# The first stage of a graph and attention network: ring of four x tiles, and the mixing matrix by plain fp32 products

**Trace summary.** One profiled execution on the slowest core, in us unless ns is written; L12 is line 12 of the kernel. 1 busy time (PEld: TensorE's weight loads), 2 busy tenths in 40 slices (PEclk: granted clock), 3 DMA queues, 4 the chain that ended last, 5 costly groups with the idle time before them and its releaser, 6 DMA issues.

```text
span 1698.1 us, 19668 instructions
## 1 busy us (share of the span) xinstructions
PE 1502.5 (88%) x7209; PEld 1201.1 (71%) x7209; DVE 880.7 (52%) x1634; ACT 518.9 (31%) x1083; POOL 325.9 (19%) x223
## 2 busy tenths in 40 slices
PE   2789996899999596498999998899799999999997
PEld 2577775578778574388887876777477778788885
DVE  5622344786524423647442247659666633256654
ACT  2322214671101122323213322347444453311110
POOL 4000002001100122435011221011410124034233
PEclk9899999999999698599999999999799999899999
DMA  5000264001003644301210012100000003011101
GB/s 160 27 16 0 91 211 162 1 25 63 26 24 118 216 124 133 102 0 44 70 59 26 25 58 78 42 27 1 0 1 1 25 1 102 10 38 50 37 25 61
DMA packets 53233, 96.82 MB, mean 57 GB/s; under 512 B 5461, under 2 KB 13705, under 8 KB 52880
## 3 DMA queue, kind: packets, MB, share of 16 engines
q1 hardware_dynamic: 49536, 88.47, 16.0%
q0 software_dynamic: 3600, 7.03, 1.5%
HBM read 69.37 MB, written 26.11 MB: 56 GB/s over the span
## 4 chain that ended last, share of the span: by engine, by line
PE 69%; DVE 16%; DMA 6%; ACT 4%; issue 4%; SPq 0%; DVEq 0%; ACTq 0%; POOLq 0%
PE PS L2471 14%; PE PS L2472 14%; PE PS L2473 14%; PE PS L3080 4%; PE PS L2732 3%; PE PS L2733 3%; PE PS L2669 2%; PE PS L2891 2%; PE PS L2908 2%; PE PS L2746 2%; PE PS L2747 2%; DVE chmax L2360 1%; DMA x_mix<-xq 1%; PE PS L3059 1%; DVE LNS L1651 1%
## 5 line engine op out<-in xcount | busy, mean ns | idle before, releaser
L3080 PE MATMUL PS<-P,VX 125*128 125x250 f32 (+3 forms) x352 | 126.1, 441 | 0.0
L2360 DVE TENSOR_REDUCE chmax<-PS 125x1 f32<-125x500 f32 (+2 forms) x144 | 76.0, 547 | 58.5 <-PE PS L3013 30.2
L1613 ACT ACTIVATE P<-PS 125x250 f32<-125x250 f32 (+3 forms) x176 | 73.7, 431 | 96.7 <-PE PS L3069 56.9
L3013 PE MATMUL PS<-KA,QA 128*125 128x500 f32 (+2 forms) x144 | 75.1, 551 | 10.3 <-DVE chmax L2360 4.5
L2746 PE MATMUL PS<-y_hi,AT 125*125 125x512 f32 x200 | 81.5, 407 | 2.4 <-DVE y_lo L2288 2.4
L942 POOL TENSOR_TENSOR WA_hi<-WA_was,zero 128x2048 fp32r<-128x2048 f32 x6 | 22.2, 3705 | 305.7 <-PE PS L2669 107.1
L2747 PE MATMUL PS<-y_lo,AT 125*125 125x512 f32 x200 | 80.4, 402 | 0.0
L3059 PE MATMUL PS<-QA,KA 128*125 128x250 f32 (+1 forms) x176 | 77.7, 441 | 2.0 <-ACT P L1613 2.0
L1394 ACT ACTIVATE hE_was<-PS,cols 128x500 f32<-128x500 f32 (+1 forms) x48 | 29.3, 610 | 160.7 <-PE PS L2473 160.7
L2034 DVE SCALAR_TENSOR_TENSOR acc<-PS,gate,acc 125x512 f32<-125x512 f32 x70 | 52.6, 751 | 42.0 <-PE PS L2473 41.8
L1187 ACT ACTIVATE LNS<-LNS 125x1 f32<-125x1 f32 x50 | 10.1, 203 | 199.9 <-DVE LNS L1653 199.9
(11 more groups left out here) (509 smaller groups left out, 4309.1 us busy)
## 6 DMA issues: line engine op xcount, KB each, us to landing
mW_was<-in_L_ffn_W_dram SPq DMA_DIRECT2D x16, 512.0 KB, 4.0
x_t<-in_x_dram SPq DMA_DIRECT2D x20, 250.0 KB
y_slots<-ysl SPq DMA_DIRECT2D x17, 256.0 KB, 2.0
W2all<-in_L_ffn_W_dram SPq DMA_DIRECT2D x8, 512.0 KB
W1all<-in_L_ffn_W_dram SPq DMA_DIRECT2D x8, 512.0 KB
x_mixed<-x_t SPq DMA_DIRECT2D x10, 250.0 KB
x_rows<-xnS SPq DMA_DIRECT2D x10, 250.0 KB
x_two<-X SPq DMA_DIRECT2D x10, 250.0 KB
```

The lines of the kernel that those rows point to most:

```text
L1613: drain(act.activation(P[g % NP][:, off:w], bank(key)[0:TILE, off:w], ACT.Exp), key)
L2360: ins = dve.tensor_reduce(chmax[:, a, i, q:q + 1], bank(key)[0:TILE, 0:piece_width(i, q)], AX_X, ALU.max)
L3013: ins = pe.matmul(o[:, 0:even_w], QA[:, h, blk(i, TILE)], KA[:, h, 500 * q:500 * q + even_w], start=True, stop=not diagonal)
L3080: ins = pe.matmul(o[:, off:w], VX[:, b, j, DH * a:DH * a + 2 * DH], P[g % NP][:, off:w], start=(j == 0), stop=(j == last_key(c)))
```

**Old kernel.**

| what | value |
|---|---|
| median of three runs | 1701.73 us |
| the profiled execution, and its span | 1699.8 us, 1698.1 us |
| busy: TensorE / VectorE / ScalarE / GpSimd | 1502.5 / 880.7 / 518.9 / 325.9 us |
| mean granted clock of TensorE | 0.946 |
| first x tile in VectorE (statistics, 0.70 us) | 8.46 us |
| `xnf` norm; `xn_hi`; `xn_lo`; one eviction `_lo` | 0.56; 0.64; 0.69; 0.6 us |
| `mi` products: first matmul to last | 45.50 to about 59 us |
| `g` products: first matmul to `G_hi` | 67.05 to 78.41 us |
| first matmul of `k_block(0)` | 86.30 us |
| TensorE busy in 0-10, 20-30, 60-70, 100-110 us | 0.00, 2.80, 2.95, 10.00 us |
| granted clock in 50-60, 60-70, 70-80, 80-90 us | 1.00, 0.60, 0.89, 0.83 |

**Task.**

```python
xn = _layernorm(x, axis=-1)                      # x: (1250, 512) fp32
x = x + _L0_gnn_ref(xn, ...) + _L0_mix_ref(xn[None], Wq, Wk, Wv, W1, W2)[0]

def _L0_mix_ref(x, Wq, Wk, Wv, W1, W2):
    q = x @ Wq.T
    k = x @ Wk.T
    v = x @ Wv.T
    q = softmax(q, axis=-1) * dim ** (-0.5)
    k = softmax(k, axis=-2)
    context = einsum('bnd,bne->bde', k, v)
    x = einsum('bnd,bde->bne', q, context) + x
    return x @ W1.T @ W2.T + x
```

**Change tried.**

- Four x tiles (`x4_`) make the ring of the first stage. The first four, Wk, W2 and W1 are issued at the start; Wv, Wq and the small vectors later, the vectors last.
- A row tile is normalised straight into `xn.lo32`, the place of its low half. ScalarE rounds it to `xn.hi`; VectorE makes the low halves of all ten tiles later, in three portions between the maxima of the first k block.
- W1, W2 and Wv are used whole in fp32. An `mi` block is four plain fp32 matmuls and one of ident with ident that adds the 1; ScalarE copies it to `MIf` and then rounds it to `MI.hi`, and VectorE makes `MI.lo` out of PSUM. A `g` block is four plain fp32 matmuls of `Wvp.lo32` and `MIf`.
- GpSimd's splits of W1 and Wv are gone. The vectors' transpose is the last piece of WORK.

```diff
-        WORK = [("wt", w, ib) for w in ("k", "2") for ib in range(FB)] + [("vec",)]
+        WORK = [("wt", w, ib) for w in ("k", "2") for ib in range(FB)]
         WORK += [("mi", b) for b in range(FB)] + [("g", b) for b in range(FB)]
-        WORK += [("wt", "q", ib) for ib in range(FB)]
+        WORK += [("wt", "q", ib) for ib in range(FB)] + [("vec",)]
...
-            load_x(("x", 0), xin, 0)
-            load_x(("x", 1), xin, 1)
+            load_first(0)
+            load_first(1)
             sp.dma_start(rawk[:], natural(L0_mix_Wk)).then_inc(rawk_in, 16)
+            load_first(2)
+            load_first(3)
+            sp.dma_start(raw2[:], natural(L0_mix_W2)).then_inc(raw2_in, 16)
+            sp.dma_start(W1p.lo32[:], natural(L0_mix_W1)).then_inc(unit_in[0], 16)
...
-            for i in range(2, NT):
-
-                sp.wait_ge(ln_xnf, i - 1)
-                load_x(("x", i), xin, i)
-                if i == 2:
-                    sp.dma_start(W1p.lo32[:], natural(L0_mix_W1)).then_inc(unit_in[0], 16)
-                    sp.dma_start(raw2[:], natural(L0_mix_W2)).then_inc(raw2_in, 16)
-                elif i == 3:
+            for i in range(WIDE, NT):
+
+                sp.wait_ge(ln_xnf, i - WIDE + 1)
+                load_first(i)
+                if i == WIDE + 1:
                     sp.dma_start(Wvp.lo32[:], natural(L0_mix_Wv)).then_inc(unit_in[1], 16)
-                elif i == 4:
-                    load_vectors()
-                elif i == 5:
+                elif i == WIDE + 3:
                     sp.dma_start(rawq[:], natural(L0_mix_Wq)).then_inc(rawq_in, 16)
+            load_vectors()
...
-            split("W1")
-            split("Wv")
...
-                    hi(key, {"k": WA, "2": W2T, "q": WB}[w].hi[:, ib, :], bank(key))
+                    if w == "2":
+                        completed(act, key)
+                        drain(act.activation(W2T.lo32[:, ib, :], bank(key), ACT.Copy), key)
+                    else:
+                        hi(key, {"k": WA, "q": WB}[w].hi[:, ib, :], bank(key))
                 elif key[0] == "mi":
                     b = key[1]
-                    act.wait_ge(mi_sum, b + 1)
-                    act.activation(MI.hi[:, b, :], MI.lo32[:, b, :], ACT.Copy).then_inc(mi_hi, 1)
+                    completed(act, key)
+                    act.activation(MIf[:, b, :], bank(key), ACT.Copy).then_inc(mi_whole, 1)
+                    hi(key, MI.hi[:, b, :], bank(key))
...
-                    completed(dve, key)
-                    drain(dve.tensor_copy(MI.lo32[:, b, :], bank(key)), key)
-                    carried(dve, key)
-                    sl = slice(b * 128, (b + 1) * 128)
-                    dve.tensor_tensor(MI.lo32[:, b, sl], MI.lo32[:, b, sl], ident[:], ALU.add).then_inc(mi_sum, 1)
-                    dve.wait_ge(mi_hi, b + 1)
-                    dve.tensor_tensor(MI.lo[:, b, :], MI.lo32[:, b, :], MI.hi32[:, b, :], ALU.subtract)\
-                        .then_inc(mi_ready, 1)
+                    lo(key, MI.lo[:, b, :], bank(key), MI.hi32[:, b, :])
...
-                    if i >= 2:
-                        completed(dve, ("xt", 0, i - 2))
-                        dve.wait_ge(ln_lo, i - 1)
-                    ln_norm(0, i, xt_[i % 2][:], xnf[i % 2][:])
-                    dve.wait_ge(ln_hi, i + 1)
-                    dve.tensor_tensor(xn.lo[:, i, :], xnf[i % 2][:], xn.hi32[:, i, :], ALU.subtract)\
-                        .then_inc(ln_lo, 1)
+                    ln_norm(0, i, x4_[i % WIDE][:], xn.lo32[:, i, :])
...
-            k_maxs(0)
+            dve.wait_ge(ln_hi, NT)
+
+            def rows_low(tiles):
+                for i in tiles:
+                    dve.tensor_tensor(xn.lo[:, i, :], xn.lo32[:, i, :], xn.hi32[:, i, :], ALU.subtract).then_inc(ln_lo, 1)
+
+            k_maxs(0, rows_low)
...
-                    product(key, opened(key), [(of(W1p, al, jb, blk(key[1])), of(W2T, al, jb, al)) for jb in range(FB)])
+                    o = opened(key)
+                    for jb in range(FB):
+                        ins = pe.matmul(o, W1p.lo32[:, jb, blk(key[1])], W2T.lo32[:, jb, :], start=(jb == 0),
+                                        stop=(jb == FB - 1), skip_group_check=True)
+                        if jb == 0:
+                            pe.matmul(o[:, blk(key[1])], ident[:], ident[:], start=False, stop=False,
+                                      skip_group_check=True)
+                    done(ins, key)
...
-                    product(key, opened(key), [(of(Wvp, al, eb, blk(key[1])), of(MI, al, eb, al)) for eb in range(FB)])
+                    o = opened(key)
+                    for eb in range(FB):
+                        ins = pe.matmul(o, Wvp.lo32[:, eb, blk(key[1])], MIf[:, eb, :], start=(eb == 0),
+                                        stop=(eb == FB - 1))
+                    done(ins, key)
```

More of the change, by code:

```diff
@@ L113, in build @@
         T0 = S[4] + 32768
-        xt_ = [at(f"x_t{r}", [125, D], F32, T0 + 2048 * r) for r in range(2)]
-        xnf = [at(f"xnf{r}", [125, D], F32, T0 + 4096 + 2048 * r) for r in range(2)]
+        x4_ = [at(f"x_t{r}", [125, D], F32, T0 + 2048 * r) for r in range(WIDE)]
+        xt_ = x4_[0:2]
+        MIf = at("MIf", [128, FB, D], F32, A0)
         bl2B = at("bl2B", [125, D], F32, T0 + 4096)
@@ L321, in build @@
         ln_lo = sem("ln_lo")
-        mi_sum, mi_hi, mi_ready = sem("mi_sum"), sem("mi_hi"), sem("mi_ready")
+        mi_whole = sem("mi_whole")
         k_max = sem("k_max")
@@ L466, in build @@
         UNITS += [("aWv", 1), ("aWq", 0), ("aWk", 1)]
-        WIDE_STAGES = ["xn", "xm0", "xa3", "xm1"]
+        WIDE_STAGES = ["x", "xn", "xm0", "xa3", "xm1"]
         X_LOADS = ["x", "xmix", "xr2", "xq", "xa3", "xm1"]
@@ L658, in build @@
             landed[region] += 16
-            unit_no[name] = (region, landed[region], sum(u != "Wqk1" for u in unit_no) + 1)
+            unit_no[name] = (region, landed[region], sum(u not in ("W1", "Wv", "Wqk1") for u in unit_no) + 1)
         def unit_pair(name):
@@ L681, in load_x, with load_first @@
                 sp.dma_start(xt_[r][:], view[i]).then_inc(x_in[r], 16)
-            load_x(("x", 0), xin, 0)
-            load_x(("x", 1), xin, 1)
+            def load_first(i):
+                r, n = x_no[("x", i)]
+                sp.dma_start(x4_[r][:], xin[i]).then_inc(x_in[r], 16)
+            load_first(0)
+            load_first(1)
             sp.dma_start(rawk[:], natural(L0_mix_Wk)).then_inc(rawk_in, 16)
+            load_first(2)
+            load_first(3)
+            sp.dma_start(raw2[:], natural(L0_mix_W2)).then_inc(raw2_in, 16)
+            sp.dma_start(W1p.lo32[:], natural(L0_mix_W1)).then_inc(unit_in[0], 16)
             def load_vectors():
@@ L754, in _ @@
             completed(sp, ("xt", 0, NT - 1))
-            sp.wait_ge(ln_lo, NT)
+            sp.wait_ge(ln_xnf, NT)
             sp.dma_start(bl2B[:], row(L0_gnn_bl2)).then_inc(row_in, 16)
@@ L1212, in _ @@
                     act.wait_ge(ln_xnf, i + 1)
-                    act.activation(xn.hi[:, i, :], xnf[i % 2][:], ACT.Copy).then_inc(ln_hi, 1)
+                    act.activation(xn.hi[:, i, :], xn.lo32[:, i, :], ACT.Copy).then_inc(ln_hi, 1)
                 if i >= 1:
@@ L1669, in work_lo @@
                     _, w, ib = key
-                    W = {"k": WA, "2": W2T, "q": WB}[w]
-                    lo(key, W.lo[:, ib, :], bank(key), W.hi32[:, ib, :])
+                    if w != "2":
+                        W = {"k": WA, "q": WB}[w]
+                        lo(key, W.lo[:, ib, :], bank(key), W.hi32[:, ib, :])
                 elif key[0] == "vec":
@@ L1688, in _ @@
             x_landed(dve, ("x", 0))
-            ln_stats(0, 0, xt_[0][:])
+            ln_stats(0, 0, x4_[0][:])
             for i in range(NT + 1):
@@ L1692, in _ @@
                     x_landed(dve, ("x", i + 1))
-                    ln_stats(0, i + 1, xt_[(i + 1) % 2][:])
+                    ln_stats(0, i + 1, x4_[(i + 1) % WIDE][:])
                 if i < NT:
-                    if i >= 2:
-                        completed(dve, ("xt", 0, i - 2))
-                        dve.wait_ge(ln_lo, i - 1)
-                    ln_norm(0, i, xt_[i % 2][:], xnf[i % 2][:])
-                    dve.wait_ge(ln_hi, i + 1)
-                    dve.tensor_tensor(xn.lo[:, i, :], xnf[i % 2][:], xn.hi32[:, i, :], ALU.subtract)\
-                        .then_inc(ln_lo, 1)
+                    ln_norm(0, i, x4_[i % WIDE][:], xn.lo32[:, i, :])
                 if i >= 1:
@@ L1705, in _, with k_maxs @@
                         work_lo(key)
-            def k_maxs(b):
+            def k_maxs(b, between=None):
                 o_ = 8 * (b % 2)
                 for c, (o, w) in enumerate(CH):
+                    if between:
+                        between(range(NT)[4 * c:4 * c + 4])
                     completed(dve, ("k", b, c))
@@ L2528, in work @@
                     if key[1] == 0:
```

(15 more changed lines are left out.)

**Outcome.** Faster: a run takes 0.57% less time than it did.

The changed kernel took 1689.11 us (median of 20 runs, 1684.4 to 1693.96) where the kernel before took 1699.45 us (20 runs, 1691.64 to 1706.32). The ratio is 0.9943, with a 95% interval from 0.9930 to 0.9955: a little over half a per cent faster, about 10 us. The forecast was 1669 us.

A forecast was written before the change was run, and what follows sets the result against it. No engine was taken to bound the kernel until the k block at 86.30 us, mostly TensorE after. The k block starts 35 us earlier, less 2 us for row splits: 1701.7 - 33 = 1669 us, range 1658 to 1684.

The forecast's parts named there:

- one mis-sized term: Mixing matrix and G: a plain fp32 matmul of 512 columns takes about 0.43 us, four 1.7 us, against 2.76 us split.
- First mixing product at about 23 us: First stage: after the first tile at 8.46 us, four VectorE rounds of 3 to 3.7 us; start at 23, not 45.50.
- The mixing copies pace tiles 4 to 7 at 4.5 us each, 18 us: Mixing products to G: ScalarE sets the pace with two more copies per pair of blocks, some 4.5 us a tile, 18 us.
- G's tail of 6 to 7 us: From G's end near 43 us to the k block: 7.9 us before, 6 to 7 without the low halves of rows.
- 2 us off for the low halves of rows: K block: row splits moved into it should hide in VectorE's waits; 2 us of the gain taken off for them.
- A throttle that takes the gain back: Whole kernel: denser start, mean clock 0.92 not 0.946, costs 42 us, ends at 1711 us; no chance of its own given.
- The milder rival, near 1690 us: First stage: tiles behind the weights and half clock in both product runs hold the start; near 1690 us, no own chance.

**Why the prediction was wrong, and where the gain came from.**

The direction was right and the size was not: 33 us were forecast, about 10 came. The main cause is one mis-sized term. The prediction put a plain fp32 matmul of 512 columns at about 0.43 us, and a block of four at 1.7 us against 2.76 us for the twelve split ones. It read the 592 ns of an entry as one matmul. Each matmul of the program has two entries, and both advance TensorE by 0.43 us: a block costs 3.44 us. The change thus made eight blocks 0.68 us dearer each, 5.4 us in all, where a saving of 8.5 us had been reckoned. The changed kernel with two of the four matmuls of each block left out, which is the length the prediction had assumed, took 1676.7 us against 1689.1 us: 12 of the 20 us missed are this term. With the split products put back alone, the stretch from the first mixing product to G's last block fell from 32.72 to 27.35 us, and the kernel took 1688.05 us, the same within its interval. The Trainium skill, page "FP8 and Floating Point Precision", section "TensorE Precision Notes", says that true fp32 makes four passes through the array. Four passes of 512 columns at 2.4 GHz are 0.85 us, an estimate from that page, and the trace agrees with 0.86 us.

**First mixing product at about 23 us.** It started at 32.3 us, and this holds the other 8 or 9 us. The prediction said that the first four tiles, W2 and W1 would land with nothing waiting, and that four rounds of VectorE work of 3 to 3.7 us would follow from the first tile's statistics at 8.46 us. Three things in it were off. The count: 8.46 us is the second tile's statistics (the first tile's started at 5.28 us), and the first mixing product stands behind the fifth tile's transpose, so that five rounds lie between and not four. In the kernel after, the statistics start at 8.88, 14.83, 19.55, 24.64 and 28.17 us, and the product at 32.27 us. The wait: the third tile landed only at about 14.8 us, and VectorE sat idle for 4.20 us before it, since it takes the statistics of the next tile before the norm of this one. The length: a round is a chain through ScalarE and back, 4.7 us and not 3.7 while Wk's blocks are split. The wait for the fifth tile, issued at 10.65 us when the first norm freed its place and landed at 24.6 us behind W2 and W1, is the longest piece of the chain, but it was nearly hidden: VectorE idled for 0.31 us there. With W1 issued behind tiles 4 and 5 (counted from 0) it was gone, and the first mixing product came just 1.3 us earlier. In this stage loads, evictions and norms are all near the limit, and it gave back little when one of them was freed.

**Why a tile of 250 KB lands late.** These two stretches of the changed kernel show columns of loads dense with weights, and of loads mostly of tiles. They give stretch and length in us, busy time and instructions of TensorE, its weight loads, VectorE, ScalarE and GpSimd, then granted clock, DMA share and GB/s:

```profile
10.00:20.00 10.00, 5.79 (x24) 4.67 (x24) 4.48 (x11) 3.12 (x7) 0.00 (x0) 1.00 0.77 224
```

```profile
34.00:40.00 6.00, 6.00 (x15) 2.99 (x14) 1.55 (x3) 2.21 (x5) 0.00 (x0) 1.00 0.34 127
```

In the first, megabytes of weights are under way; in the second, the last of Wq, x tiles and small vectors, and the share falls to 0.34, 127 GB/s. The Trainium skill, page "DMA: Bandwidth & Descriptors", section "Why a DMA increments its semaphore by 16 and not by 1", says that a load from a hardware queue is spread over the largest number of engines, at most 16, that divides the slowest dimension of both its sides. For 125 rows that would be 5 of 16, a share of 0.31, and the trace's 0.34 is near it; weights with 128 partitions would use all 16. No run changed the shape of a tile, and the second stretch holds some of Wq too, so that this cause fits the share but was not tested.

**The mixing copies pace tiles 4 to 7 at 4.5 us each, 18 us.** With blocks of 3.44 us TensorE was the pace, and from the first mixing product to the last of G it took 32.7 us where 20 were forecast. With half of each product left out, the stretch from the first mixing product at 32.6 us to the k block at 61.1 us took 28.5 us, where the prediction had 28, and had ScalarE and VectorE in its chain. So the thought was sound for the length that was assumed.

**G's tail of 6 to 7 us.** From the last block of G out of PSUM to the k block it took 7.3 us, near the forecast, but that is partly luck. The 7.9 us "before" ran from the third block of G (78.41 us); from the last one (81.62 us) the kernel before took 4.7 us. The tail grew because in the new order of work the ninth tile's transpose and the vectors' stand behind G too. The prediction's own sum also slips here: 43 us and a tail of 6 to 7 make 49 to 50 us, not 51.

**2 us off for the low halves of rows.** They cost less than that, and the lower clock cost more. The lead was 14.0 us at the start of the k block, 12.2 us at the transposes behind it, and 9.4 us at the next transposes (103.25 us against 112.64). The first 1.9 us are two parts. From its first matmul's start to its last the k block took 9.35 us against 8.18, 1.2 us more, because TensorE ran at its lower clock for longer. Then TensorE sat idle for 3.57 us against 2.88, 0.7 us more, with low halves in the chain:

```profile
78.35 2.50 DVE xn_lo L1730 x4
...
81.47 1.29 DVE xn_lo L1730 x2
...
85.45 2.47 PE PS L2580 x10
```

The other 2.8 us went behind that: the ten transposes took 2.47 us where they took 1.33 before, and the next nine matmuls started 0.42 us apart and not 0.23. The kernel before, in its chain:

```profile
97.64 1.33 PE PS L2565 x10
```

**A throttle that takes the gain back.** It had been named as the strongest way to end slower. The mean granted clock stayed 0.946, before and after, so this did not happen to the kernel as a whole. In and right behind the k block it did in small: the parts at the lower clock are 4.0 us of the 14.0.

**The milder rival, near 1690 us.** The prediction also named a start held up by tiles behind the weights and by half clock in both runs of products, near 1690 us. The kernel took 1689.1 us, but this is luck in the number. With W1 out of the tiles' way the kernel took 1688.48 us, not to be told from it; only the first run of products was slow at its start, and 12 us of the miss are the price of a plain fp32 matmul, which that rival did not hold.

**Where the 10 us came from.** They came from two parts. The larger is the ring of four x tiles with its loads issued early: with a ring of two and the old order put back alone the kernel took 1697.3 us, and its k block started at 81.4 us and not at 72.3, because each tile's load waits for a norm again (4.3 to 7.6 us for each of four tiles). The other is the short chain from the mixing matrix to G, with the 1 added on TensorE and both halves made straight out of PSUM: put alone into the kernel before, it shrank the gap ahead of G from 8.11 to 2.46 us and took 1694.9 us against 1701.7, with the k block 4.5 us earlier. The two together are 9.1 and 4.5 us at the k block, 13.6 of the 14.0 us seen. The rest nearly cancels: with the ring of two the first mixing product still came 4.4 us earlier than in the kernel before (41.10 us against 45.50), with GpSimd silent and rows normalised in place, and the plain products lost 5.4 us. That the two cancel fits the 1688.05 us with split products and GpSimd's splits put back, but no run took GpSimd's silence or the rows in place alone.

**What to carry to other kernels.**

Before a duration of the trace becomes the price of an instruction, divide the row's count by the number that the program issues, and take the pace from the distance of starts. A plain fp32 product that replaces three rounded ones is worth it only where the splitting is what waits; here it cost TensorE 5.4 us, and the gain came from loads issued earlier and from a shorter chain between two products. When a load is freed, look for the round of work that stands right behind it: the chain names a wait with its whole length, and the idle time of the engine that waited says how much of it was felt.

**What the runs showed of the hardware.**

- A plain fp32 matmul of 512 columns is two entries in the trace, 592 ns each, that advance TensorE by 0.43 us each at the 2.4 GHz level; a float32r one is a single entry that advances it by 0.23 us. In the stretch from 41 to 65 us the granted clock was 1.00.
- GpSimd's operations on 2048 elements a partition, beside VectorE, stretched norms out of SBUF, one of them from 0.56 to 1.71 us. In the kernel before they also stretched a low half from 0.69 to 3.31 us. Evictions out of PSUM beside them kept 0.67 us. The stretched ones ended 0.3 to 0.6 us after the GpSimd operation beside which they began: in the kernel before, two norms at 26.69 and 35.35 us behind operations that ended at 26.41 and 35.06 us, and the low half at 30.70 us behind one that ended at 30.14 us. The Trainium skill, page "GPSIMD Engine Reference", section "1. Specifications", says that GpSimd shares its SBUF interfaces with VectorE and that they contend when VectorE has two SBUF inputs or works in a mode of two ports; the low half, with two SBUF inputs, agrees with it.
- TensorE had made G and the transposes of Wq at the upper level (a granted clock of 1.00 from 40 to 70 us) before it fell idle for 3.52 us ahead of the k block. The k block then ran at the 1.2 GHz level, one each 0.42 us, for 5.1 us. In the kernel before the same block came behind 2.54 us of idle time and ran at that level for 2.8 us. Ahead of the transposes behind the k block TensorE was idle for 3.57 us in the kernel after, and the granted clock was 0.50 in the next 6 us; in the kernel before it was idle for 2.88 us, and the clock stayed at 1.00. The kernel after, then the kernel before:

```profile
85.40:91.40 6.00, 5.95 (x19) 5.29 (x20) 1.94 (x5) 1.47 (x3) 0.00 (x0) 0.50 0.01 3
```

```profile
97.60:101.00 3.40, 3.36 (x20) 3.05 (x21) 1.84 (x5) 1.36 (x3) 0.00 (x0) 1.00 0.00 0
```

- The granted clock of a stretch does not tell the whole pace. In the kernel before, the first split mixing products start 0.43 us apart up to 48.4 us and 0.23 us apart from then on, yet the granted clock of that first stretch (45.5 to 48.4 us) is 1.00. Why is not shown; the distance of starts is the surer reading.

```profile
47.12 0.43 PE PS L2471
```

```profile
45.50:48.40 2.90, 2.90 (x7) 2.35 (x8) 1.70 (x5) 0.43 (x2) 0.00 (x0) 1.00 0.03 10
```
